# Wider stationary tiles on TensorE: column halves of a 64-row product joined to 64x128, and two token halves of a 128-row product joined to 128x128

**Profile.** How to read it: one execution, slowest core, us unless ns; L and a number is a source line. 1 busy time by engine, 2 the same in 40 slices (tenths; PEclk the granted TensorE clock), 3 DMA queues, 4 the chain that set the end, 5 groups by cost and what they waited for, 6 DMA issues and landing times.

```text
span 61.8 us, 2985 instructions; the slowest of 8 cores (60.1 to 61.8 us)
## 1 busy us (share of the span) xinstructions
PE 52.6 (85%) x1266; PEld 40.9 (66%) x1266; DVE 39.9 (65%) x169; ACT 39.3 (64%) x91; POOL 24.6 (40%) x39
## 2 busy tenths in 40 slices
PE   3998986969387997778799999999999999999800
PEld 2552364557146786667688978878898988799800
DVE  2994526799999394788750599504889149519660
ACT  0622429786943999799089847599922899794000
POOL 5728706066689875789739000000840000000000
PEclk9999999999999999999999999999999999999998
DMA  0679503796510000000000000000001000010001
GB/s 0 180 140 251 116 27 58 260 300 210 192 11 0 11 0 5 11 0 0 0 16 0 11 0 11 0 0 11 0 0 53 0 0 11 0 42 5 11 0 42
DMA packets 2261, 3.06 MB, mean 50 GB/s; under 512 B 840, under 2 KB 1864, under 8 KB 2120
## 3 DMA queue, kind: packets, MB, share of 16 engines
q1 hardware_dynamic: 1816, 2.42, 15.0%
q10 hardware_dynamic: 432, 0.46, 3.0%
HBM read 2.68 MB, written 0.20 MB: 47 GB/s over the span
## 4 chain that ended last, share of the span: by engine, by line
PE 65%; DMA 12%; ACT 9%; DVE 5%; issue 4%; SPq 1%; DVEq 0%
PE ps L862 19%; PE ps L843 17%; DMA wgvo_in<-in_wgvo 7%; PE ps L799 6%; DMA x_all<-in_x 5%; PE ps L774 5%; PE ps L784 5%; ACT keys L319 3%; PE ps L738 3%; ACT prob L338 3%; PE ps L818 2%; ACT probT L343 2%; PE ps L752 2%; PE ps L809 2%; PE ps L763 2%
## 5 line engine op out<-in xcount | busy, mean ns | idle before, releaser
L353 ACT ACTIVATE hid<-ps,const 128x256 f32<-128x256 f32 x48 | 18.1, 501 | 3.5 <-PE ps L843 3.5
L862 PE MATMUL ps<-w_sb,hid 128*64 128x64 f32 x384 | 12.7, 223 | 0.1
L862 PEld LDWEIGHTS ps<-w_sb,hid 128*64 128x64 f32 x384 | 11.9, 138 | 0.4 <-issue 0.2
L843 PE MATMUL ps<-z,w_sb 64*64 64x256 f32 x192 | 11.9, 380 | 0.0
L843 PEld LDWEIGHTS ps<-z,w_sb 64*64 64x64 f32 x192 | 7.7, 133 | 1.4 <-ACT hid L353 0.2
L574 DVE SCALAR_TENSOR_TENSOR x_all<-ps,wexp,x_all 128x64 f32<-128x64 f32 x24 | 5.7, 279 | 2.8 <-PE ps L862 2.6
L272 POOL TENSOR_TENSOR prob<-prob,row_inv 128x512 f32<-128x512 f32 x6 | 6.3, 1043 | 2.8 <-DVE row_inv L490 2.8
L267 POOL TENSOR_TENSOR score<-score,row_max 128x512 f32<-128x512 f32 x6 | 6.2, 1043 | 2.6 <-DVE row_max L482 2.6
L774 PE MATMUL ps<-keys,z_both 64*64 64x256 f32 x48 | 4.5, 394 | 2.7 <-ACT keys L319 1.5
L799 PE MATMUL ps<-probT,vals 128*64 128x64 f32 x96 | 4.6, 229 | 1.2 <-ACT probT L343 0.8
L343 ACT ACTIVATE probT<-ps 128x512 f32<-128x512 f32 x6 | 3.6, 605 | 3.0 <-PE ps L784 2.9
(11 more groups left out here) (75 smaller groups left out, 85.8 us busy)
## 6 DMA issues: line engine op xcount, KB each, us to landing
w_sb<-in_w SPq DMA_DIRECT2D x1, 1024.0 KB, 7.6
w_sb<-in_w SPq DMA_DIRECT2D x1, 512.0 KB, 10.0
wqk_in<-in_wqk ACTq DMA_DIRECT2D x2, 160.0 KB, 3.6
wgvo_in<-in_wgvo SPq DMA_DIRECT2D x1, 320.0 KB, 4.6
mask_bias<-in_mask SPq DMA_DIRECT2D x1, 192.0 KB, 2.5
out<-x_all SPq DMA_DIRECT2D x3, 64.0 KB, 1.5
x_all<-in_x ACTq DMA_DIRECT2D x1, 128.0 KB, 3.1
x_all<-in_x SPq DMA_DIRECT2D x1, 64.0 KB, 2.6
```

Source lines behind the costliest of these rows:

```text
L353: last = a_.activation(hid[:, m, e, :], pair_of(HIDDEN, u)[:, e, GT * f:GT * f + GT], ACT.Gelu, bias=col(K_B1 + 2 * (m % BP) + e))
L843: last = t_.matmul(dst[half(b), e, GT * f:GT * f + GT], w1_sb[half(e), c:c + C], z2[half(e), g, :], start=True, stop=True)
L862: last = t_.matmul(ps[half(i), Y_BANKS[u], c:c + C], hid[:, 2 * u + f, e, tok], w2_sb[:, 2 * (2 * (u % EP) + f) + e, :], start=(f == 0), s ...
```

**Timings so far.**

- time, median of 3 runs: 63.72 us (63.42 to 64.09)
- profiled execution, slowest core's span: 61.8 us (cores 60.1 to 61.8)
- TensorE matmul busy: 52.6 us (85%), 1266 records
- VectorE busy: 39.9 us (65%)
- ScalarE busy: 39.3 us (64%)
- GpSimd busy: 24.6 us (40%)
- chain that ended last, by engine: TensorE 65%, DMA 12%, ScalarE 9%, VectorE 5%, issue 4%

**Computes.**

```python
x = x + conv(ln_c(x))      # conv: q, k, v, gate products; softmax; (gate * o) @ Wo + bo
t = to_tokens(x)
# ffn, on layernorm(t):
gate_logits = xf @ Wg + bg
top_w, top_i = top_k(gate_logits, 2); top_w = softmax(top_w)
for e in range(8):
    h = gelu(xf @ W1[e] + b1[e])                     # 64 -> 256
    out = out + w_dense[:, e:e+1] * (h @ W2[e] + b2[e])   # 256 -> 64
t = t + out
```

**Patch.** In `fill_keys`, `fill_gate`, `prob_transpose` and `hidden` the two matmuls on a row half that filled the two column halves of the result become one with 128 columns of stationary operand. In `out_project` and `combine` the two matmuls for the two token halves become one with a stationary operand of 128x128; in `logits` they become one of 64x128. The moving operands, the results and the order of the functions are the same.

```diff
 def fill_keys(g):
                 for r in range(0, HB, 2):
-                    for b in range(2):
-                        for i in range(2):
-                            c = slice(P * (r + i) + C * b, P * (r + i) + C * b + C)
-                            last = t_.matmul(dst[half(b), i, GT * (r // 2):GT * (r // 2) + GT], wkey[half(i), c], z_both[half(i), g, :],
-                                             start=True, stop=True)
+                    for i in range(2):
+                        c = slice(P * (r + i), P * (r + i) + P)
+                        last = t_.matmul(dst[:, i, GT * (r // 2):GT * (r // 2) + GT], wkey[half(i), c], z_both[half(i), g, :],
+                                         start=True, stop=True)
 def fill_gate(g):
-                for b in range(2):
-                    for i in range(2):
-                        c = slice(P * i + C * b, P * i + C * b + C)
-                        last = t_.matmul(dst[half(b), i, 0:GT], wgvo_in[half(i), c], z_both[half(i), g, :], start=True, stop=True)
+                for i in range(2):
+                    last = t_.matmul(dst[:, i, 0:GT], wgvo_in[half(i), P * i:P * i + P], z_both[half(i), g, :], start=True, stop=True)
 def prob_transpose(p):
                 for r in range(HB):
-                    for q in range(2):
-                        for i in range(2):
-                            c = S * (2 * r + q)
-                            last = t_.matmul(dst[half(q), i, S * r:S * r + S], prob[half(i), p, c:c + S], ident[half(i), half(i)],
-                                             start=True, stop=True)
+                    for i in range(2):
+                        last = t_.matmul(dst[:, i, S * r:S * r + S], prob[half(i), p, P * r:P * r + P], ident[half(i), half(i)],
+                                         start=True, stop=True)
 def out_project(p):
                 for f in range(2):
-                    for i in range(2):
-                        last = t_.matmul(oproj_ps[half(i), :], gated[:, p, f, half(i)], wo_half[:, f, :], start=(f == 0), stop=(f == 1))
+                    last = t_.matmul(oproj_ps, gated[:, p, f, :], wo_half[:, f, :], start=(f == 0), stop=(f == 1))
 def logits(g):
-                for i in range(2):
-                    for k in range(GP):
-                        tok = slice(P * k + S * i, P * k + S * i + S)
-                        last = t_.matmul(dst[half(i), k, 0:E], z2[half(k), g, tok], const[half(k), K_FWG:K_FWG + E], start=True, stop=True)
+                for k in range(GP):
+                    last = t_.matmul(dst[:, k, 0:E], z2[half(k), g, P * k:P * k + P], const[half(k), K_FWG:K_FWG + E], start=True, stop=True)
 def hidden(u):
                 for f in range(2):
-                    for b in range(2):
-                        for e in range(2):
-                            c = P * (2 * (2 * pair + f) + e) + C * b
-                            last = t_.matmul(dst[half(b), e, GT * f:GT * f + GT], w1_sb[half(e), c:c + C], z2[half(e), g, :],
-                                             start=True, stop=True)
+                    for e in range(2):
+                        c = P * (2 * (2 * pair + f) + e)
+                        last = t_.matmul(dst[:, e, GT * f:GT * f + GT], w1_sb[half(e), c:c + P], z2[half(e), g, :],
+                                         start=True, stop=True)
 def combine(u):
                         for f in range(2):
-                            for i in range(2):
-                                tok = slice(P * k + S * i, P * k + S * i + S)
-                                last = t_.matmul(ps[half(i), Y_BANKS[u], c:c + C], hid[:, 2 * u + f, e, tok],
-                                                 w2_sb[:, 2 * (2 * (u % EP) + f) + e, :], start=(f == 0), stop=(f == 1))
+                            last = t_.matmul(ps[:, Y_BANKS[u], c:c + C], hid[:, 2 * u + f, e, P * k:P * k + P],
+                                             w2_sb[:, 2 * (2 * (u % EP) + f) + e, :], start=(f == 0), stop=(f == 1))
```

**Forecast.** The prediction took TensorE to bound the kernel from about 30 us on. Removed records give 0.8 + 0.4 + 0.4 = 1.6 us, less 0.2 us for ScalarE, net 1.4 us: 63.72 - 1.4 = 62.3 us, range 60.9 to 64.8 us.

**After the run.** Run time went up by 24.5%.

The change makes the kernel slower: 80.5 us (median of 4, 78.73 to 82.71) against 63.91 us (median of 4, 63.42 to 64.45). The ratio, 1.245 with a 95% interval of 1.225 to 1.264, compares fast executions alone, those of 78.73 and 79.61 us with the change. In three of the four executions of the changed kernel one core had a low granted clock: 0.947 at 79.61 us, 0.949 at 81.38 us and 0.937 at 82.71 us, with spans of 77.8, 79.6 and 80.9 us on that core.

A forecast was written before the change was run, and what follows sets the result against it.

The forecast's parts named there:

- TensorE is the bound from 30 us on: Chain of waits: runs almost wholly through combine and hidden from about 30 us, idle at most a tenth of a microsecond.
- The work streamed hardly falls, since the narrow tiles run side by side: All joined products: records fall, combine 384 to 192 and hidden 192 to 96, but the work streamed hardly does.
- A record costs a fixed 4 ns and 0.86 ns for each moving column: Combine and hidden: estimate fitted to 31.6 and 59 ns a record; joined combine record 59 ns, against two at 63.
- 456 fewer records give 1.6 us: TensorE records removed: combine's 192 give 0.8 us, hidden's 96 give 0.4, the rest some 0.4; 1.6 us in all.
- ScalarE becomes the limit at the end and takes 0.2 us back: Kernel's end: last gelus end at 56.36 us, just ahead of last combines at 56.51, so 0.2 us is taken off.
- The way to a slower kernel: Joined combine: whole-array loads can't hide; half showing adds 5.3 us, about 68 us; slower by over 1% had chance 0.20.

**Why the prediction was wrong.**

The prediction was 62.3 us with a range of 60.9 to 64.8, faster; measured were 80.5 us (78.73 us in the lowest of four executions), against 63.91 us before.

**The main cause.** Each product reloads its stationary operand, a load of float32 costs about 0.84 ns for each stationary column, and combine streams only 64 columns on each load. With 64 stationary columns load and stream are about equally long (some 54 and 55 ns, estimates) and overlap, and the two column halves of the array do this side by side: 63 ns for a pair of records. With 128 stationary columns one load takes some 107 ns on the one tile that is left, the streaming vanishes beneath it, and the record that replaces the pair takes 116 ns. Four kernels show it: with the joined combine's moving operand cut to 32 or doubled to 128 columns a record took 119 or 118 ns; with its stationary operand cut to 96 or 64 columns, 89 or 63 ns. So the price is some 10 ns and 0.83 ns for each stationary column, and the moving columns don't enter it up to 128.

Of the median span of the cores, 60.8 us before and 74.9 us after, combine alone put back to halves took off 9.5 us and left 65.4. With keys, gate, logits and hidden alone joined it was 61.8 us, so by difference the transposes of the probabilities and the output projection cost 65.4 - 61.8 = 3.6 us. Both have 64 moving columns, and their matmul rows show the same amount: busy 10.5 us in place of 6.9. The rest is 61.8 - 60.8 = 1.0 us, and the three make the 14.1 us. Some 0.4 us of the rest lies in the second and third key product, 1.09 in place of 0.90 us each; why they lose that, with 256 columns to stream, no run shows.

The Trainium skill ("TensorEngine Tiling (Array Packing)", section "Key Properties") says that different tiles can load weights and multiply in parallel. The runs agree: one column half alone needed 2.02 us for two combines, as long as both halves together.

**Step by step.**

- *TensorE is the bound from 30 us on.* Right; it is why the loss came through almost undiminished. Twelve combines at 1.86 for 1.02 us make 10.1 us, and putting combine alone back won 9.5 us of span.
- *The work streamed hardly falls, since the narrow tiles run side by side.* Right, and shown: with one token half of combine computed and the other left out, on one column half of the array, two combines took 2.02 us, as both halves together did before. But the same holds for the loads, and the prediction did not draw it.
- *A record costs a fixed 4 ns and 0.86 ns for each moving column, so a joined combine record would cost 59 ns in place of 63 for the pair.* This is the step that failed. It had no term for the stationary operand. The two rows it was fitted to, both with 64 stationary columns, could not show one: in combine load and stream were equally long, in hidden the load was hidden. Measured: 116 ns. For hidden the same form gave 4 + 256 x 0.86 / 2 = 114 ns a joined record, and 1.93 us / 16 = 121 ns were measured: near, since the stream does set the pace there.
- *456 fewer records give 1.6 us.* No gain shows. With hidden, keys, gate and logits alone joined, 144 records fewer, the median span rose by 1.0 us.
- *ScalarE becomes the limit at the end and takes 0.2 us back.* It never came to this: after the change ScalarE waits 8.6 us for hidden products in place of 3.5, and its last gelus end 2 us ahead of the combine that needs them.
- *The way to a slower kernel: the weights for the whole array can't be loaded beneath a stream, about 68 us.* It named the right part, the loads, but the wrong mechanism and half of the size. Loads and streams do overlap on the whole array (128 moving columns cost no more than 32); the load is simply the longer. It adds 53 ns for each of 192 joined combine records, where the rival had 27, and acts on the transposes and projections too. The Trainium skill ("TensorE: Matmul & The Clock Gate", section "The mechanism") says in its list of what overlaps that a weight load overlaps with a running matmul only when the row group differs; a little above, it also lets a load for a background buffer be pulled ahead. The measurements differ from the first rule and decide: on the same 128 rows and the same columns a record took 63 ns with 64 stationary and 64 moving columns, and 118 ns with 128 and 128, where load and stream in turn would need some 109 and 217 ns by the estimates above.

**What in the profile before could have told.** The weight loads of combine were busy in 11.9 of its 12.7 us, those of hidden in 7.7 of 11.9 us. A load row that is busy almost as long as its matmul row is the hint of a second bound about as high; a change that doubles its columns on one tile has to be priced by it. It is a hint alone, since loads overlap one another: their mean of 138 ns is longer than the 63 ns between the records of one column half.

**What to carry to other kernels.**

Price a float32 matmul by the longer of its stationary and its moving columns, for each array tile, and count how many tiles work side by side. Joining column halves cost little here where the moving operand is clearly longer than the joined stationary one (256 against 128 columns: two hidden products took 1.93 for 1.89 us, though key products 1.09 for 0.90 us), and nearly doubled the time where it is shorter (64 against 128). Fewer instructions are no gain by themselves; look whether the weight load row of a group is busy almost as long as its matmul row before widening the stationary side.

**What the runs showed of the hardware that was not expected.**

The granted clock fell in some of these kernels and not in others, in two ways.

**On all cores.** With the joined combine's moving operand cut to 32 columns (the right half of the output left out) the kernel took 92.6 us. On core 0 (columns: stretch and length in us, busy of PE, PEld, DVE, ACT, POOL with counts, granted clock, DMA share, GB/s):

```profile
20.00:46.30 26.30, 25.37 (x372) 22.67 (x368) 13.48 (x65) 17.61 (x43) 10.36 (x14) 1.00 0.01 2
46.30:57.00 10.70, 10.70 (x67) 10.63 (x67) 3.50 (x16) 2.30 (x7) 2.10 (x4) 0.65 0.03 8
49.50:57.00 7.50, 7.50 (x38) 7.43 (x38) 2.01 (x9) 0.00 (x0) 0.00 (x0) 0.50 0.04 11
57.00:84.40 27.40, 27.40 (x189) 24.16 (x188) 7.67 (x40) 8.47 (x23) 0.00 (x0) 0.62 0.01 3
```

TensorE is busy for all of 46.3 to 57.0 us, with four combines in a row. Some 3 us into them the clock falls from 2.4 to 1.2 GHz, 0.50 of full speed, with no idle time ahead of it. With 128 moving columns and as many loads of the same size, core 0 over the same stretch:

```profile
46.30:57.00 10.70, 10.70 (x118) 10.00 (x118) 4.98 (x22) 4.38 (x13) 2.10 (x4) 1.00 0.03 8
```

All eight cores had a mean clock of 0.71 to 0.91 in all three executions with 32 columns, and of 0.978 to 1.000 in the one with 128. The two kernels differ in the moving operand of combine alone; the busy time of TensorE's records does not tell them apart. Why the clock fell stays open.

**On single cores.** In three of four executions of the changed kernel one core had a mean clock of 0.937 to 0.949, and with combine alone put back to halves it was again three of four, at 0.926 to 0.951. Core 2 and then core 0 of one execution of that kernel, first TensorE in order of time (start us, us, instruction, idle time before it), then the same columns as above:

```profile
28.38 1.12 PE L794 MATMUL ps<-probT,vals 128*64 128x64 f32 x16 [0.41 <-DVE x_all L503]
```

```profile
28.40:38.20 9.80, 9.80 (x86) 8.75 (x88) 3.30 (x20) 4.42 (x11) 4.18 (x6) 0.50 0.01 3
31.00:39.20 8.20, 8.20 (x75) 7.28 (x75) 1.67 (x15) 4.29 (x11) 2.96 (x5) 0.54 0.00 1
```

```profile
28.44 0.69 PE L794 MATMUL ps<-probT,vals 128*64 128x64 f32 x16 [0.41 <-DVE x_all L503]
```

```profile
31.00:39.20 8.20, 8.20 (x164) 7.75 (x163) 4.21 (x33) 5.55 (x15) 2.33 (x5) 1.00 0.01 3
```

Core 2's clock fell to 0.50 behind 0.41 us in which TensorE waited for VectorE, and stayed there for about 10 us although TensorE was busy throughout; core 0 had the same wait and kept its full clock. From 31.0 to 39.2 us core 2 does 75 records for the other's 164, and it ends with a span of 69.4 us for 65.1. The time of the kernel is that of its slowest core: with such a core it was 71.2 to 71.7 us, without one 68.8. With one token half of combine left out, core 0 of the one execution fell behind the same wait, to a mean of 0.926. It does not always take a wait just ahead: in the execution with 128 moving columns core 3 fell to 0.50 at about 31.2 us, inside a joined transpose, and came back at 34.6.

Where transposes, projections and combine kept the narrow form, no core fell under 0.99. With all of them joined and combine at 96 stationary columns none fell under 0.986 in the one execution. Which of the joined products brings it about on these single cores, and why on one core and not on its neighbours with the same work, stays open; no run isolated it.
